# Inverse root of the variance from its bits and three Newton steps on VectorE, in place of a square root on ScalarE

**Profile.** One profiled execution on the slowest core, in us unless ns is written; L12 is line 12 of the kernel. 1 busy time (PEld: TensorE's weight loads), 2 busy tenths in 40 slices (PEclk: granted clock), 3 DMA queues, 4 the chain that ended last, 5 costly groups with the idle time before them and its releaser, 6 DMA issues.

```text
span 1418.3 us, 20529 instructions
## 1 busy us (share of the span) xinstructions
PE 1362.8 (96%) x6784; PEld 1101.6 (78%) x6784; DVE 1135.0 (80%) x2038; ACT 876.3 (62%) x2336; POOL 663.4 (47%) x524
## 2 busy tenths in 40 slices
PE   6987799999999999999999999999999999998998
PEld 5776577787778778787878777778887888877887
DVE  6677788888888888888888888888888888886664
ACT  5644466666666666666676666666766666666451
POOL 0004266555655565546555655565556555660000
PEclk9999999999999999999999999999999999999999
DMA  6001122222222222222222222222222222220011
GB/s 229 15 31 45 37 52 66 74 58 52 67 75 61 53 68 75 60 53 67 75 60 53 67 75 60 52 64 75 58 51 68 75 60 52 68 52 1 31 45 46
DMA packets 49577, 85.99 MB, mean 61 GB/s; under 512 B 7616, under 2 KB 8512, under 8 KB 49472
## 3 DMA queue, kind: packets, MB, share of 16 engines
q1 hardware_dynamic: 49472, 84.68, 22.0%
HBM read 38.52 MB, written 4.19 MB: 30 GB/s over the span
## 4 chain that ended last, share of the span: by engine, by line
PE 87%; DVE 8%; ACT 3%; issue 1%; DMA 0%; SPq 0%; DVEq 0%; ACTq 0%
PE ps L382 15%; PE ps L384 14%; PE ps L383 14%; PE ps L482 12%; PE ps L508 12%; PE ps L483 11%; PE ps L522 4%; DVE qT L927 2%; PE ps L515 2%; ACT qT L674 2%; PE ps L491 1%; DVE bn L779 1%; PE ps L388 1%; PE ps L437 1%; DVE x L887 1%
## 5 line engine op out<-in xcount | busy, mean ns | idle before, releaser
L482 PE MATMUL ps<-xT_hi,codes 128*128 128x512 f32 x768 | 329.0, 428 | 11.0 <-DVE vT L927 3.1
L927 DVE SCALAR_TENSOR_TENSOR qT<-ps,qks,qT 128x512 f32<-128x512 f32 x384 | 287.6, 749 | 56.1 <-ACT qT L674 28.5
L483 PE MATMUL ps<-xT_lo,codes 128*128 128x512 f32 x768 | 303.3, 395 | 0.0
L681 ACT ACTIVATE probs<-ps,nmax 128x128 f32<-128x128 f32 (+1 forms) x512 | 207.9, 422 | 113.0 <-DVE nmax L954 113.0
L1066 POOL TENSOR_TENSOR qT<-qT,cosq 128x512 f32<-128x512 f32 x128 | 165.6, 1294 | 233.6 <-DMA swap<-qT 233.4
L382 PE MATMUL ps<-w_hi,oT_hi 128*128 128x512 f32 (+1 forms) x544 | 228.8, 421 | 2.5 <-DVE oT_lo L813 2.5
L482 PEld LDWEIGHTS ps<-xT_hi,codes 128*128 128x128 f32 x768 | 144.7, 188 | 95.8 <-ACT qT L674 35.6
L597 ACT ACTIVATE oT_hi<-ps 128x512 fp32r<-128x512 f32 (+1 forms) x144 | 86.0, 597 | 209.9 <-PE ps L384 172.7
L384 PE MATMUL ps<-w_lo,oT_hi 128*128 128x512 f32 (+1 forms) x544 | 212.8, 391 | 0.0
L383 PE MATMUL ps<-w_hi,oT_lo 128*128 128x512 f32 (+1 forms) x544 | 212.4, 390 | 0.0
L1066 POOL TENSOR_TENSOR kT<-kT,cosk 128x512 f32<-128x512 f32 x32 | 41.4, 1295 | 354.6 <-DMA swap<-kT 354.6
(11 more groups left out here) (97 smaller groups left out, 2438.6 us busy)
## 6 DMA issues: line engine op xcount, KB each, us to landing
swap<-qT SPq DMA_DIRECT2D x256, 128.0 KB, 2.3
raw<-qkv_codes SPq DMA_DIRECT2D x48, 256.0 KB, 2.9
raw<-o_codes SPq DMA_DIRECT2D x32, 256.0 KB, 2.9
scl<-o_scales SPq DMA_DIRECT2D x32, 256.0 KB, 3.3
swap<-kT SPq DMA_DIRECT2D x64, 128.0 KB, 2.3
out<-x SPq DMA_DIRECT2D x8, 512.0 KB, 2.8
x<-x_in SPq DMA_DIRECT2D x1, 2560.0 KB, 13.2
qT<-f_weights SPq DMA_DIRECT2D x8, 256.0 KB, 6.2
```

The lines of the kernel that those rows point to most:

```text
L482: pe.matmul(to, codes[:, u, c, :], xT_hi[:, duo, c, :], start=True, stop=False, skip_group_check=True)
L483: pe.matmul(to, codes[:, u, c, :], xT_lo[:, duo, c, :], start=False, stop=True, skip_group_check=True).then_inc(p_done, 1)
L681: mm = act.activation(probs[:, at:at + w], s_ps[:, at:at + w], ACT.Exp, bias=nmax[:, t, h:h + 1], accum_out=rsum[:, t, h:h + 1])
L927: dve.scalar_tensor_tensor(out=to, in0=bank_of((n, c)), scalar=scale_of(n, c), in1=to, op0=ALU.mult, op1=ALU.add).then_inc(ev_done, 1)
```

**Timings so far.**

| what | value |
|---|---|
| median of 3 runs | 1418.38 us |
| the profiled execution: time, span | 1420.14 us, 1418.3 us |
| busy TensorE / VectorE / ScalarE / GpSimd | 96% / 80% / 62% / 47% of the span |
| share of the chain that ended last: PE, DVE, ACT | 87%, 8%, 3% |
| TensorE waits in 0 to 260 us for: norm's output (L606), once, at the start | 9.6 us |
| ... for vT from the gate (L859), 5 times, longest 6.2 | 9.7 us |
| ... for oT_lo, the low part of the LoRA input (L813), 7 times | 2.5 us |
| TensorE waits in 1290 to 1419 us for pT_lo (L813), 2 times, longest 2.3 | 3.2 us |
| table loads of ScalarE in 0 to 300 us: at the square root (L601), at the exponent of the gate (L625) | 9 and 8, 1.28 us each |

**Task.**

```python
def _layernorm(x, axis=-1, eps=1e-05):
    m = jnp.mean(x, axis=axis, keepdims=True)
    v = jnp.var(x, axis=axis, keepdims=True)
    return (x - m) / jnp.sqrt(v + eps)
...
    def _L0_ffn_ref(x, base_W, gate_W, lora_A, lora_B):
...
        base = xf @ base_W.T
        logits = xf @ gate_W.T
        top_vals, top_idx = jax.lax.top_k(logits, TOP_K)
        top_probs = jax.nn.softmax(top_vals / TEMP, axis=-1)
...
        h = jnp.einsum('nd,erd->ner', xf, lora_A)
        h = h * (gate_full * SCALING)[:, :, None]
        lora_out = jnp.einsum('ner,eor->no', h, lora_B)
        out = base + lora_out
...
    x = x + 0.5 * _L0_ffn_ref(_layernorm(x, axis=-1), ...)
    x = x + _L0_attn_ref(_layernorm(x, axis=-1), ...)
    x = x + 0.5 * _L0_ffn_ref(_layernorm(x, axis=-1), ...)
```

**Modification.** The variance's inverse root is no longer `1 / Sqrt(v)` (square root on ScalarE, reciprocal and one Newton step on VectorE). VectorE takes the bits of v as an integer, shifts them right by one, subtracts them from a constant (this is the seed), and makes three Newton steps, each of three small instructions. The chain of `root_steps` has 12 instructions on VectorE where it had 6, and waits for nothing on ScalarE. `gates` is merged into `gate_steps`, so that the gate's first four steps too alternate with root steps. `in_turn` takes one step of each chain in turn, the gate's first; both chains now have 12.

```diff
+RSQRT_SEED, NEWTON = 0x5f3759df, 3
...
-            def root(c, lo, hi):
-                act.wait_ge(v_done, c + 1)
-                act.activation(ln_s[:, lo:hi], ln_v[:, lo:hi], ACT.Sqrt).then_inc(root_done, 1)
...
-                if ahead or behind:
-                    root(c, 0 if ahead else 2, 4 if behind else 2)
...
-                if last:
-                    root(ROOTS1, 0, 4)
...
-            root(0, 0, 2)
...
-            root(1, 2, 4)
...
             def root_steps(c, lo, hi):
                 m = c + 1
                 w = slice(lo, hi)
-                dve.wait_ge(root_done, m)
-                dve.reciprocal(ln_r[:, w], ln_s[:, w]).then_inc(r_done, 1)
-                yield
-                dve.wait_ge(r_done, m)
-                dve.tensor_tensor(ln_t[:, w], ln_r[:, w], ln_r[:, w], ALU.mult).then_inc(ln1_done, 1)
-                yield
-                dve.wait_ge(ln1_done, m)
-                dve.tensor_tensor(ln_s[:, w], ln_t[:, w], ln_v[:, w], ALU.mult).then_inc(ln2_done, 1)
-                yield
-                dve.wait_ge(ln2_done, m)
-                dve.tensor_scalar(ln_t[:, w], ln_s[:, w], -0.5, 1.5, ALU.mult, ALU.add).then_inc(ln3_done, 1)
-                yield
-                dve.wait_ge(ln3_done, m)
-                dve.tensor_tensor(rstd[:, w], ln_r[:, w], ln_t[:, w], ALU.mult).then_inc(rstd_done, 1)
-                yield
+                dve.wait_ge(v_done, m)
+                dve.tensor_scalar(ln_t[:, w].bitcast(I32), ln_v[:, w].bitcast(I32), 1, None, ALU.logical_shift_right)\
+                   .then_inc(half_done, 1)
+                yield
+                dve.wait_ge(half_done, m)
+                dve.tensor_scalar(ln_r[:, w].bitcast(I32), ln_t[:, w].bitcast(I32), -1.0, float(RSQRT_SEED), ALU.mult, ALU.add)\
+                   .then_inc(seed_done, 1)
+                yield
+                dve.wait_ge(seed_done, m)
+                for k in range(NEWTON):
+                    if k:
+                        dve.wait_ge(r_done, (NEWTON - 1) * c + k)
+                    dve.scalar_tensor_tensor(out=ln_t[:, w], in0=ln_r[:, w], scalar=-0.5, in1=ln_r[:, w],
+                                             op0=ALU.mult, op1=ALU.mult).then_inc(sq_done, 1)
+                    yield
+                    dve.wait_ge(sq_done, NEWTON * c + k + 1)
+                    dve.tensor_tensor(ln_s[:, w], ln_t[:, w], ln_v[:, w], ALU.mult).then_inc(prod_done, 1)
+                    yield
+                    dve.wait_ge(prod_done, NEWTON * c + k + 1)
+                    more = k + 1 < NEWTON
+                    dve.scalar_tensor_tensor(out=(ln_r if more else rstd)[:, w], in0=ln_s[:, w], scalar=1.5, in1=ln_r[:, w],
+                                             op0=ALU.add, op1=ALU.mult).then_inc(r_done if more else rstd_done, 1)
+                    yield
                 dve.wait_ge(rstd_done, m)
                 dve.scalar_tensor_tensor(out=nmr[:, w], in0=mv[:, w, 0], scalar=-1.0, in1=rstd[:, w],
                                          op0=ALU.mult, op1=ALU.mult).then_inc(nmr_done, 1)
@@ -812,21 +812,23 @@
             def split_lo(to, src, hi, done):
                 dve.tensor_tensor(to, src, f32(hi), ALU.subtract).then_inc(done, 1)
 
-            def gates(m):
+            def gate_steps(m):
                 dve.wait_ge(ge_done, m)
                 dve.tensor_copy(logits[:, :, :], ge_ps[:, 0:2 * EW].rearrange("p (t n) -> p t n", t=2)[:, :, 0:E])\
                    .then_inc(logit_done, 1)
+                yield
                 dve.wait_ge(logit_done, m)
                 for t in range(2):
                     mm = dve.max(top[:, t, :], logits[:, t, :])
                 mm.then_inc(top_done, 1)
+                yield
                 dve.wait_ge(top_done, m)
                 dve.tensor_tensor(gap[:, :], top[:, :, 1], top[:, :, 0], ALU.subtract).then_inc(gap_done, 1)
+                yield
                 for t in range(2):
                     mm = dve.max_index(topi[:, t, :], top[:, t, :], logits[:, t, :])
                 mm.then_inc(topi_done, 1)
-
-            def gate_steps(m):
+                yield
                 dve.wait_ge(topi_done, m)
                 dve.tensor_copy(topf[:, :, :], topi[:, :, 0:2]).then_inc(topf_done, 1)
                 yield
@@ -897,8 +899,6 @@
                 if phase == 0 and last:
                     for f in FIRST[:1]:
                         chunks(f)
-                if not last:
-                    gates(n)
                 in_turn(*([gate_steps(n)] * (not last) + [root_steps(c, lo, hi)] * chain))
                 if not last:
                     dve.wait_ge(hth_done, n)
```

More of the change, by code:

```diff
@@ L208, in build @@
         swap_in = [sem(f"swap{k}_in") for k in range(SWAPS)]
-        bn_done, mv_done, v_done, root_done = (sem(n) for n in ("bn_done", "mv_done", "v_done", "root_done"))
-        r_done, ln1_done, ln2_done, ln3_done = (sem(n) for n in ("r_done", "ln1_done", "ln2_done", "ln3_done"))
+        bn_done, mv_done, v_done, half_done = (sem(n) for n in ("bn_done", "mv_done", "v_done", "half_done"))
+        seed_done, sq_done, prod_done, r_done = (sem(n) for n in ("seed_done", "sq_done", "prod_done", "r_done"))
         rstd_done, nmr_done = sem("rstd_done"), sem("nmr_done")
```

**After the run.** Slower: a run takes 0.61% more time than it did.

The changed kernel took 1427.51 us (median of 4 executions, 1426.9 to 1428.25), the kernel before 1418.26 us beside it. The ratio is 1.0061 with a 95% interval of 1.0046 to 1.0076: 9.2 us slower, 6.5 to 10.8 by the interval.

A forecast was written before the change was run, and what follows sets the result against it. TensorE, 87% of the chain that ended last, bounds the kernel and waits only in the start and first FFN stage. Terms: 1.7 + 3.3 + 4.0 + 1.2 - 0.8 = +9.4 us; forecast 1427.5 us, range 1421.5 to 1432.5.

The forecast's parts named there:

- The square roots and table loads on ScalarE lie hardly on the path: ScalarE: removed square roots and table loads (1.28 us each) run ahead of their data in idle time, little on path.
- The start costs 1.7 us: Start: ln_v to nmr's end goes from 1.6 to 2.6 us, a second chain precedes pT_lo; TensorE starts 1.7 us later.
- nmr falls behind the gated product, and the normalisation delays the split of hT; 3.3 us in five positions: FFN positions 2 to 5 and 7: nmr about 0.75 us later, behind hg's products; about 0.65 us lost each, +3.3.
- Position 6, beside GpSimd, costs 4 us more: Position 6, while GpSimd rotates: five more root steps ahead of hg and nmr behind it cost about 4 us more.
- The closing position costs 1.2 us: Behind the last FFN position: the chain stands alone, so its added steps cost +1.2 us.
- The last attention item gives 0.8 us back: Last attention item: it loses its table load ahead of pT_hi, -0.8 us.
- Nothing can absorb it later: Later stages: TensorE has no gaps there, so none of the +9.4 us can be absorbed.
- The strongest case against the forecast: Root steps wholly hidden, normalisation off the path, vT 0.3 us sooner per position: 1416 us; faster was given 0.06.

The follow-up runs named there:

- the kernel with the interleaving alone: Kernel before with only the gate's first four steps merged into the alternating steps, square root still on ScalarE; 1419.76 us, 0.9996 of before.

**Why the prediction was right or wrong.**

The prediction was 9.4 us slower, 1427.5 us; measured were 9.2 us, 1427.51 us. (1418.38 and 9.4 make 1427.8; the figure given is 0.3 us lower.) The main cause is the one it named. Twelve small dependent VectorE steps in place of six (and a square root) make the factors of the normalisation late, nmr the last of them, and TensorE waits for what follows: 1.2 to 1.4 us at the start, 2.9 us in positions 2 to 5 and 7, 2.6 us in position 6 beside GpSimd, 1.2 us in the closing position. With two of the three Newton steps left out, and the six steps that remain placed as before the change, the kernel took 1414.85 us, 4.4 us less than before the change.

That the total came within 0.2 us is in part luck. In the profiled pair the loss up to the first scores is 8.9 us where the terms add up to 10.2, and 2.1 us are won behind them where 0.8 were forecast: 6.8 us in all. The medians are 9.2 us apart because the execution profiled before was 1.9 us slower than its median and the one after 0.6 us faster than its own.

- *The square roots and table loads on ScalarE lie hardly on the path.* Right: ScalarE lost 41.6 us of work, and its gain is seen in the last attention item and as 0.3 us of vT in positions 2 to 4. With six steps on VectorE and no square root, the kernel was 4.4 us faster than before the change, and in the last item the wait for pT_lo went from 2.32 to 0.20 us. The Trainium skill, page "ScalarE: Activation LUTs", section "What ACT_TABLE_LOAD costs", gives about 1283 ns for the load and about 1380 ns for a drain, 2.66 us in all for each switch. The load is 1.28 us in this trace as well, but no drain can be seen: before the change a square root of 0.21 us ended at 49.79, the load began at 49.80 and the exponent at 51.09.
- *The start costs 1.7 us.* The reason, two chains of twelve steps at 0.2 us, is as predicted; the size is 1.2 to 1.4 us. TensorE's first FFN matmul is 1.37 us later in this pair of traces. In the four traces whose start has six steps and a square root it lies between 13.84 and 14.89 us (mean 14.42), in the two with twelve steps at 15.51 and 15.72. At the LoRA matmul of position 1 the difference is 1.85 us; the last 0.5 us is clock, not steps: TensorE went at the lower level until about 21 us, before until 18.8. In the other trace with twelve steps the LoRA matmul of position 1 is at 41.52 us, only 1.0 to 1.1 us behind the four.
- *nmr falls behind the gated product, and the normalisation delays the split of hT; 3.3 us in five positions.* Right in kind and nearly in size: 2.28 us in positions 2 to 5, 0.61 us in position 7, so 2.9. This is shown by two runs from both sides. With nmr alone moved behind the product, and not one instruction added, the kernel took 1421.98 us beside 1419.3, and positions 2 to 5 lost 0.77 us each. With two Newton steps in place of three, so nine steps and nmr ahead of gate, those positions took 0.5 us less than before the change, and the kernel 1417.39 us. The loss is nearly a step and not a slope: among the kernels without a square root, going from six steps to nine cost 0.12 us a position there, and going from nine to twelve 0.69.
- *Position 6, beside GpSimd, costs 4 us more.* The mechanism was right and this term was mis-sized: 2.56 us. The five more root steps ahead of the product made vT 2.06 us later, since several of them passed between two GpSimd operations, and the late nmr, itself 0.71 us long there, added 0.50 us behind it. Here the loss does follow the number of steps: without a square root the position took 24.22 us with six steps, 25.50 with nine and 26.51 with twelve. With GpSimd held back from position 6 that position was 0.26 us longer than in the kernel before treated alike, and no root or gate step ahead of the product took over 0.3 us; so the stalls need GpSimd. The Trainium skill, page "SBUF — State Buffer", section "SBUF: two separate sides", calls the port pair that VectorE and GpSimd share an exclusive lock, held for the whole instruction and wanted by VectorE for operations with two SBUF inputs or in a two-port mode. The trace agrees as far as it goes: the stalled steps end with GpSimd's operation, and the reciprocal, with one input, took 0.17 us even there. But a TENSOR_SCALAR with one input took 1.23 us; by that rule it would be in the two-port mode, which no run here shows.
- *The closing position costs 1.2 us.* Right: 1.16 us, from the LoRA matmul of position 7 to the end of the wait for kT (+7.30 to +8.46). In four traces with six steps this way takes 13.39 us, in the two with twelve 14.55 and 14.58.
- *The last attention item gives 0.8 us back.* Mis-sized: 2.6 us in the profiled executions. The shorter wait is worth 1.0 us (1.32 for 2.32); the other 1.6 us is the clock, a term that the sum had not at all. It is not a sure gain: in the kernel before with nmr written late the same wait of 2.32 us was followed by matmuls at the full level.
- *Nothing can absorb it later.* Held for TensorE's waits, of which the second FFN stage has none. But the way from the first scores to the last item took between 1127.3 and 1130.8 us in eight traces, long or short by where the clock fell (last section) and not by the number of root steps, so a difference below 3 us between single traces says nothing of the change.

The strongest case against the forecast, root steps wholly hidden and 1416 us, is what the kernel comes near with two Newton steps (1417.39 us), though not for that reason alone: up to the first scores its trace is 3.6 us behind the kernel before, and it wins that back behind them, in part by the clock. In positions 2 to 5 the forecast rests on nmr being the twelfth of twelve rounds.

Two things stay open. Three Newton steps cost 10.1 us more than two by medians, but 5.2 us by the traces up to the first scores and 8.9 by their spans; 3.2 us of the latter lie in the attention stage, where both kernels have the same instructions, and 0.6 at the last item's wait for pT_lo. And with GpSimd held back in both kernels their distance went from 9.2 to 3.7 us by medians and from 6.8 to 1.3 by the spans of their traces; position 6 explains 2.3 of these 5.5, and 2.5 lie in the attention stage. In both the clock of TensorE is the candidate, told of below, and no run isolated it.

**What to carry to other kernels.**

Before work is moved to another engine to free the first, ask who reads the result, and which instruction stands behind that reader in its own stream: here nmr, the last factor of the normalisation, stood 0.6 us behind the start of the product for TensorE, with nine steps in place of twelve 0.7 us ahead of it, and the normalisation pushed back a split that TensorE was waiting for, while the freed table loads had been in idle time. When two chains take turns, what counts is the round in which the last result falls, and a chain may grow for next to nothing until it passes the instruction that others wait for; here, in positions without GpSimd, three added steps cost 0.1 us a position and the next three 0.7. Many tiny VectorE steps are dearest where GpSimd works beside them (here up to 1.2 us for a step of 0.16 us), and moving GpSimd's work only helps if it does not meet another VectorE chain.

**What the runs showed of the hardware.**

TensorE's clock falls to its lower level (0.50 of full, 1.2 of 2.4 GHz) after some of the waits, and it is not the same waits each time. Stretches of the changed kernel and then of the one with two Newton steps, with busy time of each engine, the granted clock as the third number from the end, DMA share and GB/s:

```profile
172.00:178.00 6.00, 2.60 (x6) 1.56 (x6) 2.96 (x10) 2.50 (x4) 0.00 (x0) 0.50 0.00 0
178.00:184.00 6.00, 6.00 (x26) 5.02 (x26) 4.22 (x7) 2.38 (x7) 2.62 (x3) 0.70 0.43 105
184.00:190.00 6.00, 4.66 (x22) 2.65 (x19) 5.76 (x10) 5.92 (x22) 5.86 (x5) 1.00 0.19 71
190.00:200.00 10.00, 8.60 (x41) 7.22 (x41) 6.81 (x10) 5.83 (x12) 9.86 (x9) 0.83 0.23 54
```

```profile
172.00:178.00 6.00, 6.00 (x29) 4.89 (x29) 5.07 (x8) 2.48 (x5) 1.65 (x2) 0.79 0.26 60
178.00:184.00 6.00, 4.59 (x22) 2.74 (x20) 5.76 (x10) 6.00 (x24) 5.71 (x5) 1.00 0.43 117
184.00:190.00 6.00, 4.84 (x28) 3.77 (x27) 5.17 (x8) 5.27 (x12) 6.00 (x6) 1.00 0.29 66
190.00:200.00 10.00, 10.00 (x49) 8.28 (x48) 8.25 (x13) 4.86 (x18) 9.66 (x8) 1.00 0.33 93
```

The first has a second fall behind the first scores, at 190 to 200 us (0.83); the second has none. The way from the first scores to the last item took 1130.8 us in the first and 1127.6 us in the second; in the kernel before, which also falls there (0.89 and 0.82 at 178 to 190 us), 1130.5 us. The eight traces part in two by this. In four the clock fell again behind the first scores, each time at or right behind TensorE's wait for v_lo (1.40 to 1.63 us), and there the way from the first scores to the last item took 1130.5 to 1130.8 us. In the other four that wait was 0.77 to 1.16 us, the clock stayed at the full level, and the way took 1127.3 to 1128.7 us. Three of these four had gone about 10 us on end at the lower level around the start of that stage (0.50 at 166 to 172 us), so what the attention stage seems to win was in part lost before it: the kernel with the interleaving alone was 1.5 us behind the kernel before at the first scores and 1.7 us ahead of it at the last item.

Executions of one kernel differ by as much: 25 of the kernel before lay between 1415.25 and 1421.4 us. With nmr written late, the two executions with a mean granted clock of 0.994 took 1419.01 and 1420.24 us, three at 0.992 took 1421.84 to 1422.87, and the one at 0.990 took 1425.27. With two Newton steps, four at 0.993 and 0.994 took 1415.81 to 1416.63 us and five at 0.990 and 0.991 took 1417.70 to 1419.67. In the kernel before the two do not go together so: 1415.92 and 1421.4 us both have 0.992. The Trainium skill, page "TensorE: Matmul & The Clock Gate", part 1, says that the point at which the clock changes differs from run to run of one kernel. The traces here are of different kernels and show only the like of it: of the four with a wait of 2.32 us in the last item, three go at the lower level behind it and one, the kernel before with late nmr, at the full level. That the clock alone makes the 3 us is argued from these rows, and not shown.
